# Half of the softmax normalisations moved from GpSimd to ScalarE, with new instruction orders, in an eight-core transformer layer

## The chip, the cores and the metric

The kernel runs on the 8 cores of one Trainium2 chip, four on each of two dies. Each core works alone on its share of the tokens; nothing is exchanged between them. The metric is the device time of the slowest core in microseconds. TensorE is called PE in the rows (PEld is its weight load), VectorE DVE, ScalarE ACT, GpSimd POOL and SyncE SP.

## The reference, cut to what matters

A transformer layer on x of shape (2, 512, 512): layer norm, attention with rotary positions over weights that are given as codes from 0 to 15 and scales for each 128 rows, and a gated feed-forward layer, both added to x.

```python
w = (codes - 8.0) * repeat(scales, 128, axis=0)              # for Q, K, V and O
q, k, v = (layernorm(x) @ w_of(n) for n in "qkv")            # 32 heads of Q, 8 of K and V, 128 wide
k, v = repeat(k, 4, axis=heads), repeat(v, 4, axis=heads)    # after rope(q), rope(k)
scores = q @ k.T * 128 ** -0.5 + causal_mask
x = x + (softmax(scores) @ v) @ w_of("o")
g, u = rms(layernorm(x)) @ gate_w.T, rms(layernorm(x)) @ up_w.T
x = x + (silu(g) * u) @ down_w.T                             # 1792 wide
```

## The kernel before

**Tiling.** A core takes one batch and every fourth of its 512 tokens as queries (128 rows); it computes K and V of all 512 tokens for itself. The loop runs over 8 groups g, each one head of K and V and four heads of Q. Four query tiles n = 0 to 3 of a group each hold 32 tokens of all four heads; tile n sees 128, 256, 384 or 512 keys.

**A group's steps.** SP loads the codes (`load.K`, `.Q`, `.V`, `.O`: 256, 1024, 256 and 1024 KB, `.O` with 1024 KB of scales behind it), each into one of two slots by the group's parity. GpSimd, or ScalarE for V from group 1 on, turns them into f16 (`convert`, lines 419 to 428). TensorE multiplies them with the normed tokens (`project`, line 949), in four blocks of 128 rows for each of K, Q and V. ScalarE takes the first block out of its PSUM bank with the scales applied (`scaled`, 618), VectorE adds the other three to it (`summed`, 756). Two banks serve all projections after group 0, so each product waits until the one before the last is taken out. ScalarE swaps the halves of K and Q (`swap`, 657), GpSimd and VectorE make the rotary products (`cosine`, `sine`, `rope_sum`, 452 to 491). Then for each tile: `scores` (977) on TensorE; `masked` (782) on VectorE adds the mask and finds the lowest value; `exp` (636) on ScalarE with the sum; `recip` (792) on VectorE; `normed` (462) multiplies the tile in place by its row's reciprocal; `turn` (986) on TensorE transposes it; `copy_pt` (643) on ScalarE copies it out. `probs` has three buffers, so `masked` of a tile waits for the `turn` of the tile three before. `values` (1003) multiplies with V (turned by `turn_v`, copied by `copy_v`). Two of the four heads go through weights made by VectorE (`weigh`, 797) and `out` (1018), the other two through `exact`, `o_hi`, `o_lo`, `exact_out`, `scale_exact` and, on GpSimd, `to_own` (598); all end in one bank. In the last group all four heads go through weights. `warm` steps (1059) are matmuls whose result nobody reads, fourteen (`warm.a`) at the start and eight (`warm.z`) near the end of the attention part.

`normed` before is a step of GpSimd for all four tiles; the helper already takes either engine, and has one semaphore for each tile:

```python
            if ops is nc.scalar:
                last = ops.activation(p, p, ACT.Identity, scale=by)
            else:
                last = ops.tensor_scalar(p, p, by, 1.0, ALU.mult, ALU.mult)
            last.then_inc(p_normed[n], 1)
```

**The second layer.** After the last `out`, VectorE norms the sum (`y`, `z`), TensorE turns it, and twelve units of weights are multiplied (`unit`, 1100 and 1112): units 0 and 1 whole, the others each in a high and a low part which ScalarE or VectorE make (`split_hi`, 494; `split_lo`, 503) in three slots. ScalarE does the Silu (744), VectorE the gating (831), TensorE turns the result (`turn_h`, 1138).

**What sets the order.** Each engine runs a list of steps that is written out (lines 95 to 182): name, tile or matrix, and the group behind the `@`. An engine runs its list in order and stops at each semaphore wait, so what stands behind a waiting step waits too. SP's loads wait as follows: a load of K, Q or V for group g waits until the codes of group g - 2 are converted (line 538), a load of O until those of g - 2 are used (535 and 536), and its scales until `scale_exact` of g - 2 is done (543). In the list of before, `load.V@4` is the first that meets a conversion done on ScalarE that is not yet done, and `load.Q@5` stands behind it with `load.O@1` between.

```python
                else:
                    after(sp, code_conv[w], g - 1)
```

## Time and profile before

| | |
|---|---|
| Time, median of 3 runs | 185.62 us (185.46 to 186.21) |
| The profiled execution | 186.22 us, of it 184.1 us span of its slowest core, core 2 |
| Spans of the 8 cores | 179.8 to 184.1 us |
| Mean granted TensorE clock | 0.981 to 1.000 (core 2: 0.991, core 1: 1.000) |
| Bytes moved by core 2 | 42.96 MB, 233 GB/s over the span |
| Attention part | to about 145 us, the second layer after it |

The span runs from the first to the last instruction of a core; the rows are of the slowest core unless they name another. A group's or stretch's busy time is the sum of its instructions' durations where they don't overlap. Matmuls are pipelined: a record of 512 columns lasts 0.38 us but the next starts 0.22 us later, so a busy TensorE is not one at its peak. An idle time is put down to the instruction that released the wait last.

### The profile page before, as it was taken

How to read it: one execution, taken by the hardware profiler on the slowest of the kernel's cores; microseconds unless marked ns; L12 is line 12 of the kernel's file. 1: busy time of each engine (PE TensorE's matmuls, PEld its weight loads, DVE VectorE, ACT ScalarE, POOL GpSimd, SP SyncE). 2: the span in 40 equal slices, each digit the busy share in tenths (PEclk: the TensorE clock that was granted, in tenths of full speed). 3: DMA queues.
4: the chain of work that ended last, by engine and by line, in shares of the span. 5: the costliest groups of instructions: out<-in, count | busy, mean ns of one | idle time of the engine just before them, and what ended most of it. 6: DMA issues, size and time to landing. Idle time of an engine off the chain costs nothing.

```text
span 184.1 us, 3152 instructions; the slowest of 8 cores (179.8 to 184.1 us)
## 1 busy us (share of the span) xinstructions
PE 164.3 (89%) x928; PEld 106.5 (58%) x928; DVE 154.7 (84%) x356; ACT 112.6 (61%) x248; POOL 106.4 (58%) x103
## 2 busy tenths in 40 slices
PE   6865576789899899999989998999999999999993
PEld 6754134236546456666557655865666645888871
DVE  1887998579988999989999997998859997699961
ACT  3154356948868968889757965986766043271810
POOL 2037499838658899979959995879874000000000
PEclk9999999799999999999999999999999999999999
DMA  5899999925999989999649998997792596000001
GB/s 139 231 293 248 318 301 315 345 100 127 341 306 325 333 265 274 340 338 306 253 109 304 308 402 253 306 299 290 228 392 82 199 343 259 0 2 0 0 0 57
DMA packets 8512, 42.96 MB, mean 233 GB/s; under 512 B 944, under 2 KB 1328, under 8 KB 4528
## 3 DMA queue, kind: packets, MB, share of 16 engines
q1 hardware_dynamic: 8496, 42.77, 71.5%
q8 instruction: 7, 0.11, 0.2%
q14 instruction: 9, 0.07, 0.1%
HBM read 42.50 MB, written 0.26 MB: 232 GB/s over the span
## 4 chain that ended last, share of the span: by engine, by line
PE 47%; DMA 12%; DVE 8%; issue 4%; POOL 3%; ACT 0%; DVEq 0%; ACTq 0%
PE bank L1135 11%; DMA codes_in<-qkv_codes 7%; PE bank L1023 6%; PE bank L1015 6%; DMA codes_in<-o_codes 5%; PE bank L983 4%; PE bank L1108 4%; PE bank L974 4%; PE bank L992 3%; PE bank L970 3%; POOL codes L427 2%; PE bank L1035 1%; PE bank L1036 1%; DVE w_lo L508 1%; DVE part L778 1%
## 5 line engine op out<-in xcount | busy, mean ns | idle before, releaser
L974 PE MATMUL bank<-xt_hi,codes 128*128 128x512 f16 x60 | 23.3, 388 | 7.9 <-DVE acc L774 2.4
L470 POOL TENSOR_SCALAR probs<-probs,recips 128x128 f32<-128x128 f32 (+3 forms) x32 | 20.6, 649 | 12.5 <-DVE recips L795 12.2
L778 DVE SCALAR_TENSOR_TENSOR part<-bank,scales_sb,part 128x512 f32<-128x512 f32 x32 | 23.9, 746 | 3.9 <-ACT part L633 2.5
L427 POOL TENSOR_SCALAR codes<-codes_in 128x512 f16<-128x512 int32 (+1 forms) x17 | 20.7, 1220 | 9.0 <-DMA codes_in<-qkv_codes 6.6
L983 PE MATMUL bank<-roped 128*128 128x128 f32 (+3 forms) x64 | 23.4, 457 | 0.1
L974 PE MATMUL bank<-xt_lo,codes 128*128 128x512 f16 x60 | 23.2, 387 | 0.0
L662 ACT ACTIVATE swapped<-acc 64x512 f32<-64x512 f32 x32 | 20.1, 629 | 3.6 <-DVE acc L774 2.7
L640 ACT ACTIVATE probs<-probs,lowest 128x128 f32<-128x128 f32 (+3 forms) x32 | 17.9, 561 | 5.7 <-DVE lowest L788 5.4
L605 POOL TENSOR_TENSOR own<-own,scaled_o 128x512 f32<-128x512 f32 x14 | 20.0, 1426 | 1.9 <-DVE scaled_o L821 1.6
L970 PE MATMUL bank<-xt_hi,codes 128*128 128x128 f16 x128 | 17.3, 220 | 3.5 <-POOL codes L427 1.6
L774 DVE SCALAR_TENSOR_TENSOR part<-bank,scales_sb,part 128x128 f32<-128x128 f32 x64 | 18.0, 342 | 1.9 <-ACT part L630 1.0
L974 PEld LDWEIGHTS bank<-xt_hi,codes 128*128 128x128 f16 x60 | 5.9, 98 | 23.0 <-DVE acc L774 4.7
L1015 PE MATMUL bank<-pt,v_sb 128*128 128x128 f32 (+3 forms) x70 | 18.8, 413 | 0.0
L1023 PE MATMUL bank<-o_weights,o_sb 128*128 128x512 f32 x36 | 18.2, 602 | 0.0
L970 PE MATMUL bank<-xt_lo,codes 128*128 128x128 f16 x128 | 17.2, 219 | 0.0
L970 PEld LDWEIGHTS bank<-xt_hi,codes 128*128 128x128 f16 x128 | 12.3, 98 | 8.0 <-issue 3.1
L1015 PEld LDWEIGHTS bank<-pt,v_sb 128*128 128x128 f32 x70 | 12.3, 190 | 7.4 <-issue 4.4
L788 DVE CUSTOM_DVE_ANT_0 probs<-bank,mask_sb 128x128 f32<-128x128 f32 (+3 forms) x32 | 15.2, 480 | 1.4 <-PE bank L983 1.0
L633 ACT ACTIVATE part<-bank,scales_sb 128x512 f32<-128x512 f32 x16 | 11.0, 685 | 8.1 <-PE bank L974 6.8
L803 DVE SCALAR_TENSOR_TENSOR o_weights<-codes_in,o_scales_sb 128x512 f32<-128x512 int32 x18 | 15.8, 889 | 0.0
L648 ACT ACTIVATE pt<-bank 128x128 f32<-128x128 f32 (+3 forms) x32 | 13.3, 436 | 1.4 <-PE bank L992 1.3
L630 ACT ACTIVATE part<-bank,scales_sb 128x128 f32<-128x128 f32 x32 | 9.1, 371 | 8.0 <-PE bank L970 8.0
(108 smaller groups left out, 389.9 us busy)
## 6 DMA issues: line engine op xcount, KB each, us to landing
codes_in<-qkv_codes SPq DMA_DIRECT2D x8, 1024.0 KB, 9.5
codes_in<-o_codes SPq DMA_DIRECT2D x8, 1024.0 KB, 10.5
o_scales_sb<-o_scales SPq DMA_DIRECT2D x8, 1024.0 KB, 9.9
codes_in<-qkv_codes SPq DMA_DIRECT2D x16, 256.0 KB, 8.6
codes_in<-down_w SPq DMA_DIRECT2D x1, 3584.0 KB, 12.8
gate<-gate_w SPq DMA_DIRECT2D x3, 1024.0 KB, 10.5
up<-up_w SPq DMA_DIRECT2D x3, 1024.0 KB, 13.5
up<-x SPq DMA_DIRECT2D x4, 256.0 KB, 4.0
```

The source lines that it names most:

```text
L427: last = ops.tensor_scalar(dst, src, -8.0, 1.0, ALU.add, ALU.mult)
L470: last = ops.tensor_scalar(p, p, by, 1.0, ALU.mult, ALU.mult)
L605: nc.gpsimd.tensor_tensor(own[:], own[:], scaled_o[:, i % 2], ALU.add).then_inc(own_added, 1)
L662: nc.scalar.activation(swapped[to, w], acc[of, w], ACT.Copy).then_inc(swap_done[w], 1)
L774: last = nc.vector.scalar_tensor_tensor(out=head_of(dst, h), in0=head_of(src[:], h), scalar=by, in1=head_of(so_far, h), op0=ALU.mult, op1= ...
L778: last = nc.vector.scalar_tensor_tensor(out=dst, in0=src[:], scalar=by, in1=so_far, op0=ALU.mult, op1=ALU.add)
L970: last = nc.tensor.matmul(to, wq[:, h, kb], own, start=xx is xt_hi, stop=xx is xt_lo)
L974: last = nc.tensor.matmul(dst[:], wk[:, kb], xx[:, kb], start=xx is xt_hi, stop=xx is xt_lo)
L983: nc.tensor.matmul(s_bank[nn % 2][:, 0:seen(n)], roped[:, g % 2, Q, n * P:(n + 1) * P], roped[:, g % 2, K, 0:seen(n)], start=True, stop=Tr ...
L1015: last = nc.tensor.matmul(to[:, u:end], v_sb[:, t], pt[:, t, u:end], start=t == 0, stop=t == end - 1)
L1023: nc.tensor.matmul(y_bank[:], o_sb[:, g % 2, n * OWN:(n + 1) * OWN], o_weights[:, nn % WEIGHTS], start=nn == 0, stop=g == NKV - 1 and n == ...
L1135: last = nc.tensor.matmul(dst, xx[:, first + k], ww[:, slot, at], start=at_first, stop=at_last)
```

## The change

`normed.2` and `normed.3` of every group leave GpSimd's list and stand in ScalarE's; `normed.0` and `normed.1` stay with GpSimd. All five lists are put into new orders; no function is changed, and the matmuls, loads and all other steps stay on their engines and keep their number. Of the lists, cut:

```diff
 SP_STEPS = in_order("""
-    load_x.0@0 load_x.1@0 load_x.2@0 load_x.3@0 load_small.scales@0 load.K@0 load.Q@0 load.V@0 load.K@2 load.K@1
-    load.Q@1 load_small.rope_k@0 load_small.rope_q@0 load.K@4 load_small.own@0 load_small.mask@0 load.Q@2 load.K@3
-    load.V@1 load.Q@3 load.V@2 load.O@0 load.V@4 load.V@3 load.Q@4 load.O@1 load.Q@5 load.V@5 load.K@5 load.K@6
-    load.Q@6 load.Q@7 load.V@7 load.V@6 load.O@2 load.K@7 load.O@3 load_ffn@2 load.O@4 load_ffn@1 load.O@5 load_ffn@3
-    load.O@6 load.O@7 load_ffn@4""")
+    load_x.0@0 load_x.1@0 load_x.2@0 load_x.3@0 load.K@0 load_small.scales@0 load.Q@0 load.V@0 load_small.rope_k@0
+    load_small.rope_q@0 load.K@1 load.V@2 load.Q@1 load_small.mask@0 load.Q@2 load.V@1 load.K@2 load.O@0 load.Q@3
+    load.K@3 load.K@4 load.Q@4 load.V@4 load.V@3 load_small.own@0 load.O@1 load.K@5 load.Q@5 load.K@6 load.V@5
+    load.K@7 load.O@2 load.Q@6 load.V@7 load.Q@7 load.V@6 load.O@3 load_ffn@2 load.O@4 load.O@5 load_ffn@1 load.O@6
+    load_ffn@4 load.O@7 load_ffn@3""")
 POOL_STEPS = in_order("""
-    center_x.2@0 convert.K@0 convert.Q@0 convert.V@0 convert.K@1 convert.K@2 convert.Q@1 cosine.K@0 cosine.Q@0
-    sine.K@0 rope_sum.K@0 cosine.K@1 convert.K@3 convert.Q@2 normed.0@0 sine.K@1 normed.1@0 cosine.Q@1 rope_sum.K@1
-    normed.2@0 normed.3@0 cosine.K@2 convert.K@4 convert.Q@3 cosine.Q@2 normed.0@1 sine.K@2 rope_sum.K@2 normed.1@1
-    normed.2@1 convert.Q@4 cosine.K@3 convert.Q@5 normed.3@1 sine.K@3 normed.0@2 rope_sum.K@3 to_own.0@0 convert.K@5
-    cosine.Q@3 cosine.K@4 normed.1@2 normed.2@2 to_own.1@0 convert.K@6 sine.K@4 normed.3@2 to_own.0@1 rope_sum.K@4
-    cosine.Q@4 convert.K@7 normed.0@3 normed.1@3 normed.2@3 convert.Q@6 to_own.1@1 convert.Q@7 sine.K@5 normed.3@3
-    normed.0@4 cosine.K@5 cosine.Q@5 normed.2@4 normed.1@4 rope_sum.K@5 to_own.0@2 to_own.1@2 cosine.Q@6 normed.3@4
-    normed.0@5 sine.K@6 to_own.0@3 cosine.K@6 rope_sum.K@6 normed.1@5 normed.2@5 cosine.K@7 normed.3@5 to_own.1@3
-    sine.K@7 normed.0@6 to_own.0@4 cosine.Q@7 normed.1@6 rope_sum.K@7 normed.2@6 normed.3@6 to_own.1@4 normed.0@7
-    to_own.0@5 to_own.1@5 normed.2@7 normed.1@7 normed.3@7 to_own.0@6 to_own.1@6""")
+    center_x.2@0 convert.K@0 convert.Q@0 convert.V@0 cosine.K@0 sine.K@0 rope_sum.K@0 convert.K@1 cosine.Q@0
+    convert.Q@1 convert.K@2 convert.Q@2 normed.0@0 cosine.K@1 normed.1@0 cosine.Q@1 sine.K@1 rope_sum.K@1 convert.Q@3
+    sine.K@2 convert.K@3 cosine.Q@2 normed.0@1 normed.1@1 cosine.K@2 rope_sum.K@2 convert.Q@4 convert.K@4 sine.K@3
+    cosine.K@3 convert.K@5 cosine.Q@3 normed.0@2 to_own.0@0 normed.1@2 rope_sum.K@3 cosine.K@4 to_own.1@0 convert.Q@5
+    sine.K@4 cosine.Q@4 convert.K@6 normed.0@3 normed.1@3 to_own.0@1 rope_sum.K@4 convert.Q@6 to_own.1@1 cosine.K@5
+    sine.K@5 normed.0@4 convert.K@7 rope_sum.K@5 normed.1@4 cosine.Q@5 cosine.K@6 to_own.0@2 convert.Q@7 to_own.1@2
+    normed.0@5 sine.K@6 cosine.Q@6 normed.1@5 rope_sum.K@6 cosine.K@7 to_own.0@3 to_own.1@3 to_own.0@4 sine.K@7
+    normed.0@6 cosine.Q@7 normed.1@6 rope_sum.K@7 to_own.1@4 normed.0@7 to_own.0@5 to_own.1@5 normed.1@7 to_own.0@6
+    to_own.1@6""")
 ACT_STEPS = in_order("""
-    root_x.0@0 root_x.1@0 root_x.2@0 x_hi.0@0 x_hi.1@0 root_x.3@0 x_hi.2@0 x_hi.3@0 scaled.K0@0 scaled.Q0@0
-    scaled.V0@0 swap.Q@0 scaled.K0@1 swap.K@0 scaled.Q0@1 exp.0@0 convert.V@1 swap.K@1 scaled.V0@1 copy_v@0 exp.1@0
-    swap.Q@1 exp.2@0 scaled.K0@2 copy_pt.0@0 exp.3@0 convert.V@2 scaled.Q0@2 copy_pt.1@0 swap.K@2 copy_pt.2@0
-    copy_pt.3@0 scaled.V0@2 convert.V@3 swap.Q@2 exp.0@1 exp.1@1 exact@0 o_hi@0 copy_o.1@0 scaled.K0@3 exp.2@1
-    copy_v@1 scaled.Q0@3 copy_pt.0@1 copy_pt.1@1 swap.K@3 convert.V@4 copy_pt.2@1 scaled.V0@3 exp.3@1 swap.Q@3 exp.0@2
...
-    copy_v@7 copy_pt.0@7 copy_pt.1@7 copy_pt.2@7 split_hi.4@0 copy_pt.3@7 copy_o.0@7 copy_o.1@7 table.Sqrt@0 z.hi@0
-    y.root@0 table.Silu@0 silu.0@0 h_hi.0@0 silu.1@0 split_hi.6@0 split_hi.7@0 silu.2@0 h_hi.1@0 h_hi.2@0 silu.3@0
-    split_hi.10@0 y.keep@0 split_hi.11@0 h_hi.3@0""")
+    root_x.0@0 root_x.1@0 x_hi.0@0 root_x.2@0 root_x.3@0 x_hi.1@0 x_hi.2@0 x_hi.3@0 scaled.K0@0 scaled.Q0@0 swap.K@0
+    scaled.V0@0 swap.Q@0 scaled.K0@1 scaled.Q0@1 exp.0@0 copy_v@0 exp.1@0 convert.V@1 scaled.V0@1 swap.Q@1 exp.2@0
+    swap.K@1 scaled.K0@2 convert.V@2 normed.2@0 copy_pt.0@0 exact@0 scaled.Q0@2 exp.3@0 copy_pt.1@0 copy_pt.2@0
+    normed.3@0 swap.K@2 scaled.V0@2 exp.0@1 exp.1@1 copy_pt.3@0 swap.Q@2 scaled.K0@3 copy_v@1 o_hi@0 exp.2@1
+    copy_pt.0@1 copy_o.1@0 convert.V@3 scaled.Q0@3 swap.K@3 normed.2@1 exact@1 copy_pt.1@1 copy_pt.2@1 exp.3@1
+    scaled.V0@3 normed.3@1 exp.0@2 copy_pt.3@1 convert.V@4 exp.1@2 exp.2@2 swap.Q@3 o_hi@1 copy_o.1@1 scaled.K0@4
+    convert.V@5 exp.3@2 copy_v@2 normed.3@2 copy_pt.0@2 scaled.Q0@4 copy_pt.1@2 normed.2@2 copy_pt.2@2 copy_pt.3@2
+    exact@2 scaled.V0@4 swap.K@4 exp.0@3 swap.Q@4 scaled.K0@5 exp.1@3 o_hi@2 exp.2@3 copy_v@3 copy_pt.0@3 copy_o.1@2
+    normed.2@3 copy_pt.1@3 scaled.Q0@5 exp.3@3 convert.V@6 swap.K@5 exp.0@4 normed.3@3 scaled.V0@5 copy_pt.2@3 exp.1@4
+    copy_pt.3@3 swap.Q@5 convert.V@7 scaled.K0@6 exact@3 exp.2@4 copy_o.1@3 o_hi@3 copy_v@4 scaled.Q0@6 copy_pt.0@4
+    copy_pt.1@4 normed.2@4 exp.3@4 copy_pt.2@4 swap.K@6 normed.3@4 scaled.V0@6 exp.0@5 exact@4 copy_pt.3@4 swap.Q@6
+    exp.1@5 exp.2@5 scaled.K0@7 exp.3@5 o_hi@4 copy_v@5 copy_pt.0@5 copy_o.1@4 normed.2@5 scaled.Q0@7 normed.3@5
+    copy_pt.1@5 exact@5 copy_pt.2@5 copy_pt.3@5 swap.K@7 exp.0@6 exp.1@6 swap.Q@7 scaled.V0@7 exp.2@6 copy_o.1@5
+    o_hi@5 copy_v@6 normed.2@6 exp.3@6 copy_pt.0@6 copy_pt.1@6 normed.3@6 copy_pt.2@6 copy_pt.3@6 exp.0@7 exp.1@7
+    exact@6 exp.2@7 copy_o.1@6 o_hi@6 normed.2@7 copy_v@7 exp.3@7 copy_pt.0@7 normed.3@7 copy_pt.1@7 copy_pt.2@7
+    copy_pt.3@7 copy_o.0@7 copy_o.1@7 z.hi@0 table.Sqrt@0 split_hi.4@0 y.root@0 table.Silu@0 silu.0@0 y.keep@0
+    silu.1@0 split_hi.6@0 h_hi.0@0 split_hi.7@0 silu.2@0 h_hi.1@0 silu.3@0 h_hi.2@0 split_hi.10@0 split_hi.11@0
+    h_hi.3@0""")
 DVE_STEPS = in_order("""
...
-    summed.Q2@0 summed.V1@0 summed.Q3@0 summed.V2@0 summed.V3@0 sine.Q@0 summed.K1@1 summed.K2@1 summed.K3@1
-    rope_sum.Q@0 summed.Q1@1 masked.0@0 summed.Q2@1 recip.0@0 summed.Q3@1 masked.1@0 masked.2@0 summed.V1@1 recip.1@0
-    summed.V2@1 summed.V3@1 masked.3@0 summed.K1@2 recip.2@0 summed.K2@2 sine.Q@1 summed.K3@2 recip.3@0 rope_sum.Q@1
-    summed.Q1@2 summed.Q2@2 summed.Q3@2 masked.0@1 weigh.0@0 summed.V1@2 masked.1@1 summed.V2@2 sine.Q@2 recip.0@1
-    weigh.1@0 summed.V3@2 o_lo@0 masked.2@1 summed.K1@3 summed.K2@3 rope_sum.Q@2 summed.K3@3 recip.1@1 masked.3@1
...
-    split_hi.2@0 weigh.0@7 weigh.1@7 weigh.2@7 weigh.3@7 split_lo.2@0 y.stats@0 y.center@0 split_lo.4@0 split_hi.3@0
-    y.var@0 z.lo@0 split_lo.3@0 y.rstd@0 gated.0@0 split_hi.5@0 split_lo.5@0 h_lo.0@0 gated.1@0 split_lo.6@0
-    split_lo.7@0 gated.2@0 split_hi.8@0 h_lo.1@0 split_lo.8@0 split_hi.9@0 split_lo.9@0 h_lo.2@0 gated.3@0
-    split_lo.10@0 h_lo.3@0 split_lo.11@0 result@0""")
...
+    summed.Q2@0 summed.V1@0 summed.Q3@0 summed.V2@0 summed.V3@0 sine.Q@0 summed.K1@1 summed.K2@1 rope_sum.Q@0
+    summed.K3@1 masked.0@0 masked.1@0 summed.Q1@1 summed.Q2@1 recip.0@0 summed.Q3@1 masked.2@0 summed.V1@1 summed.V2@1
+    summed.V3@1 sine.Q@1 recip.1@0 recip.2@0 summed.K1@2 summed.K2@2 masked.3@0 summed.K3@2 rope_sum.Q@1 summed.Q1@2
+    recip.3@0 summed.Q2@2 summed.Q3@2 masked.0@1 masked.1@1 summed.V1@2 summed.V2@2 weigh.0@0 summed.V3@2 sine.Q@2
+    recip.0@1 rope_sum.Q@2 recip.1@1 masked.2@1 summed.K1@3 summed.K2@3 o_lo@0 summed.K3@3 masked.3@1 recip.2@1
+    summed.Q1@3 summed.Q2@3 masked.0@2 summed.Q3@3 scale_exact.0@0 recip.3@1 masked.1@2 summed.V1@3 summed.V2@3
+    scale_exact.1@0 masked.2@2 recip.0@2 weigh.1@0 weigh.0@1 summed.V3@3 masked.3@2 recip.1@2 recip.2@2 o_lo@1
+    summed.K1@4 summed.K2@4 recip.3@2 sine.Q@3 summed.K3@4 rope_sum.Q@3 scale_exact.0@1 summed.Q1@4 summed.Q2@4
...
+    weigh.1@6 scale_exact.1@6 split_hi.3@0 weigh.0@7 weigh.1@7 weigh.2@7 weigh.3@7 split_hi.2@0 y.stats@0 y.center@0
+    split_lo.2@0 y.var@0 z.lo@0 split_lo.3@0 y.rstd@0 gated.0@0 split_lo.4@0 split_hi.5@0 split_lo.5@0 gated.1@0
+    split_lo.6@0 h_lo.0@0 split_lo.7@0 split_hi.8@0 gated.2@0 split_lo.8@0 h_lo.1@0 split_hi.9@0 split_lo.9@0
+    gated.3@0 h_lo.2@0 split_lo.10@0 h_lo.3@0 split_lo.11@0 result@0""")
 PE_STEPS = in_order("""
...
-    project.K0@1 project.K1@1 project.K2@1 turn_v@0 project.K3@1 project.Q0@1 project.Q1@1 project.Q2@1 scores.0@0
-    scores.1@0 project.Q3@1 scores.2@0 project.V0@1 project.V1@1 project.V2@1 scores.3@0 project.V3@1 turn.0@0
-    turn.1@0 project.K0@2 project.K1@2 project.K2@2 project.K3@2 project.Q0@2 turn.2@0 project.Q1@2 project.Q2@2
-    scores.0@1 scores.1@1 turn.3@0 project.Q3@2 turn_v@1 project.V0@2 project.V1@2 project.V2@2 values.1@0
-    project.V3@2 project.K0@3 scores.2@1 turn.0@1 project.K1@3 project.K2@3 scores.3@1 project.K3@3 project.Q0@3
-    exact_out.0@0 scores.0@2 project.Q1@3 turn.1@1 project.Q2@3 scores.1@2 turn.2@1 project.Q3@3 out.0@0 project.V0@3
...
-    values.0@7 values.1@7 own@0 out.0@7 out.1@7 out.2@7 out.3@7 warm.z@6 warm.z@5 warm.z@4 warm.z@0 warm.z@1 warm.z@7
-    warm.z@2 warm.z@3 z.turn@0 unit.0@0 unit.1@0 unit.2@0 turn_h.0@0 unit.3@0 unit.4@0 unit.5@0 turn_h.1@0 unit.6@0
-    turn_h.2@0 unit.7@0 unit.8@0 unit.9@0 turn_h.3@0 unit.10@0 unit.11@0""")
...
+    project.Q2@1 scores.2@0 project.Q3@1 scores.3@0 project.V0@1 project.V1@1 project.V2@1 turn.0@0 project.V3@1
+    project.K0@2 project.K1@2 project.K2@2 turn.1@0 project.K3@2 turn.2@0 project.Q0@2 project.Q1@2 project.Q2@2
+    scores.0@1 project.Q3@2 scores.1@1 project.V0@2 turn.3@0 project.V1@2 project.V2@2 turn_v@1 scores.2@1
+    project.V3@2 project.K0@3 values.1@0 project.K1@3 project.K2@3 turn.0@1 scores.3@1 project.K3@3 project.Q0@3
+    turn.1@1 exact_out.0@0 project.Q1@3 scores.0@2 project.Q2@3 scores.1@2 project.Q3@3 turn.2@1 project.V0@3
+    scores.2@2 turn_v@2 project.V1@3 exact_out.1@0 project.V2@3 turn.3@1 project.V3@3 scores.3@2 values.1@1 turn.0@2
+    project.K0@4 project.K1@4 project.K2@4 out.0@0 project.K3@4 project.Q0@4 exact_out.0@1 turn.1@2 project.Q1@4
...
+    turn.2@7 out.1@6 turn.3@7 values.0@7 values.1@7 own@0 out.0@7 out.1@7 out.2@7 out.3@7 warm.z@1 warm.z@7 warm.z@2
+    warm.z@3 z.turn@0 unit.0@0 unit.1@0 unit.2@0 unit.3@0 turn_h.0@0 unit.4@0 unit.5@0 turn_h.1@0 unit.6@0 unit.7@0
+    turn_h.2@0 unit.8@0 unit.9@0 turn_h.3@0 unit.10@0 unit.11@0""")
```

## Rows read from the trace of the kernel before

**Rows 1.** The page's busy time of each engine, share of the span, and instructions.
```profile
PE 164.3 (89%) x928; PEld 106.5 (58%) x928; DVE 154.7 (84%) x356; ACT 112.6 (61%) x248; POOL 106.4 (58%) x103
```

**Rows 2.** Stretches of core 2: us, busy (x instructions) by engine, PEclk, DMA share, GB/s.
```profile
13.30:35.00 21.70, 13.84 (x105) 7.42 (x106) 17.22 (x45) 12.32 (x26) 16.90 (x14) 0.98 0.98 299
35.00:65.00 30.00, 26.78 (x160) 14.70 (x158) 25.76 (x71) 23.27 (x55) 21.38 (x20) 0.96 0.81 260
65.00:110.00 45.00, 44.13 (x265) 27.12 (x264) 43.58 (x114) 35.39 (x84) 40.93 (x38) 1.00 0.90 291
110.00:140.00 30.00, 29.41 (x152) 19.21 (x152) 24.66 (x67) 21.44 (x51) 24.07 (x24) 1.00 0.85 289
```

**Rows 3.** Waits of the whole span: us in total, times, longest.
```profile
POOL probs L470 <- DVE recips L795: 12.2, 10, 2.1
...
PEld bank L974 <- ACT part L633: 3.4, 4, 1.5
...
PEld bank L992 <- POOL probs L470: 2.7, 7, 0.8
```

**Rows 4.** Groups by line and shape, GpSimd and ScalarE: busy, mean ns, idle before.
```profile
L470 POOL TENSOR_SCALAR probs<-probs,recips 128x512 f32<-128x512 f32 x8 | 6.7, 842 | 1.6 <-DVE recips L795 1.6
...
L470 POOL TENSOR_SCALAR probs<-probs,recips 128x384 f32<-128x384 f32 x8 | 5.0, 627 | 2.6 <-DVE recips L795 2.6
...
L640 ACT ACTIVATE probs<-probs,lowest 128x512 f32<-128x512 f32 x8 | 5.8, 729 | 1.5 <-DVE lowest L788 1.5
L640 ACT ACTIVATE probs<-probs,lowest 128x384 f32<-128x384 f32 x8 | 4.9, 614 | 1.6 <-DVE lowest L788 1.6
...
L648 ACT ACTIVATE pt<-bank 128x512 f32<-128x512 f32 x8 | 4.7, 592 | 0.2 <-PE bank L992 0.2
```

**Rows 5.** Timeline of TensorE, 26 to 34 us: start, us, instruction [idle before].
```profile
26.24 0.22 PE L970 MATMUL bank<-xt_hi,codes 128*128 128x128 f16 x1 [0.37 <-DVE part L778]
...
31.89 0.39 PE L974 MATMUL bank<-xt_hi,codes 128*128 128x512 f16 x1 [1.02 <-ACT codes L425]
...
33.91 0.45 PE L974 MATMUL bank<-xt_hi,codes 128*128 128x512 f16 x1 [0.98 <-ACT part L633]
```

**Rows 6.** Timeline of ScalarE, 31 to 40 us.
```profile
31.21 0.63 ACT L425 ACTIVATE codes<-codes_in 128x512 f16<-128x512 int32 x1 [0.90 <-DMA codes_in<-qkv_codes]
31.86 1.28 ACT L662 ACTIVATE swapped<-acc 64x512 f32<-64x512 f32 x2
...
39.74 0.62 ACT L425 ACTIVATE codes<-codes_in 128x512 f16<-128x512 int32 x1
```

**Rows 7.** Waits of SP's queue: us in total, times, longest.
```profile
SPq L541 <- ACT codes L425: 17.8, 3, 15.2
```

**Rows 8.** Stretches of 5 us on core 2, from 35 to 45 us.
```profile
35.00:40.00 5.00, 4.51 (x14) 1.48 (x13) 2.93 (x8) 3.53 (x9) 2.94 (x3) 0.75 0.58 226
40.00:45.00 5.00, 4.35 (x46) 3.26 (x45) 4.75 (x13) 3.78 (x10) 3.36 (x4) 1.00 0.27 50
```

**Rows 9.** The chain that ended last: start, us, piece.
```profile
47.15 13.69 DMA codes_in<-qkv_codes
...
145.44 1.78 PE bank L1061 x16
```

**Rows 10.** Timeline of GpSimd, 20 to 29 us.
```profile
20.76 1.90 POOL L427 TENSOR_SCALAR codes<-codes_in 128x2048 f16<-128x2048 int32 x1 [3.18 <-DMA codes_in<-qkv_codes]
```

**Rows 11.** The weighing on VectorE: its group, and one beside an idle GpSimd.
```profile
L803 DVE SCALAR_TENSOR_TENSOR o_weights<-codes_in,o_scales_sb 128x512 f32<-128x512 int32 x18 | 15.8, 889 | 0.0
...
49.92 0.66 DVE L803 SCALAR_TENSOR_TENSOR o_weights<-codes_in,o_scales_sb 128x512 f32<-128x512 int32 x1
```

**Rows 12.** A stretch of core 5, 20 to 25 us.
```profile
20.00:25.00 5.00, 3.91 (x11) 1.08 (x11) 3.87 (x9) 3.12 (x5) 2.73 (x2) 0.66 1.00 306
```

**Rows 13.** Second layer: timeline of VectorE at 155 us and TensorE at 157 us.
```profile
155.24 0.75 DVE L836 SCALAR_TENSOR_TENSOR h_sb<-bank,rstd,act_g 128x512 f32<-128x512 f32 x1 [0.76 <-ACT act_g L749]
...
157.69 0.49 PE L1143 MATMUL bank<-ident,h_sb 128*128 128x128 f32 x3
```

70 lines of the change are left out of this document (29 added, 41 removed).

## The prediction

> **What bounds the kernel now.** I read the page's busy shares first, then the stretches, because a share of the span mixes stages. By the busy shares [rows 1] TensorE is the fullest engine, with VectorE behind it. By the stretches [rows 2] the attention part has two halves. From 65 to 140 us TensorE is busy 44.13 of 45 and 29.41 of 30 us, and from 65 to 110 VectorE is busy 43.58 of 45: there both are full, and a freer GpSimd brings nothing by itself. From 13.3 to 65 us TensorE is idle 21.7 - 13.84 = 7.9 and 30 - 26.78 = 3.2 us, 11.1 together. What the change can gain by order lies there. ScalarE has 45 - 35.39 = 9.6 and 30 - 21.44 = 8.6 us free from 65 on, 18.2 in all; it is not full, but it empties the banks of the projections, so it stands ahead of TensorE.
>
> The waits [rows 3] say who held TensorE: ScalarE's eviction of line 633 for 3.4 us in 4 cases, the normalised probabilities of line 470 for 2.7 us in 7. GpSimd's own wait for the reciprocals, 12.2 us in 10 cases by the same view, cost nearly nothing, because GpSimd had nobody behind it in a hurry.
>
> **The change, part by part.** *The move of 16 instructions.* GpSimd gives up eight normalisations of 384 columns (627 ns) and eight of 512 (842 ns) [rows 4]: 8 x 0.627 + 8 x 0.842 = 11.8 us. On ScalarE the trace has no such instruction. Its nearest is the exp on the same tile, in place, with a scalar for each row: 614 and 729 ns [rows 4], so 8 x 0.614 + 8 x 0.729 = 10.7 us. The copy of 512 columns, 592 ns, is the bound from below. I take 10.7, as the exp has the same source, target and width. It goes into the 18.2 us that ScalarE has free from 65 us on and some before. It costs only where an eviction, a swap or a copy of transposed probabilities stands behind it: from 0 to all of 10.7 us. In the new program three of the sixteen stand directly before an eviction (normed.3@3, normed.3@4 and normed.2@5), 3 x 0.67 = 2.0 us, and TensorE has a second bank for the projections; I take half of that, +1.0 us.
>
> *The waits that move along.* GpSimd waited 2.6 + 1.6 = 4.2 us for the reciprocals of these two tiles [rows 4]. ScalarE now waits there, with copies and evictions queued behind. The new program puts at least one other instruction between exp and normalisation, mostly two or more; the tightest is group 2, where exp.3, copy_v and normed.3 follow one another while VectorE does two sums of K@4 ahead of recip.3. Bounds 0 and 4.2; I take +0.5. The 2.7 us that TensorE waited for line 470 I leave as they are.
>
> *V of group 1 earlier.* TensorE stood idle 1.02 us before 31.89 [rows 5], for ScalarE's conversion at 31.21, which waited for its DMA [rows 6]. SP now issues load.V@1 ahead of K@2, K@3, K@4 and own, which all stood ahead of it. Its place in bytes falls from 7.1 to 6.3 MB; at 0.299 MB per us [rows 2] that is 2.7 us, more than the wait. Table load, exp and the copy of V stand before it on ScalarE, so the gain has little to spare: 0 to -1.0, I take -1.0.
>
> *Eviction before swap.* After that conversion ScalarE did the swap of K, 1.28 us [rows 6], and only then scaled.V0@1, and TensorE stood 0.98 us [rows 5]. In the new program scaled.V0@1 follows the conversion at once. With some of the eviction still seen, -0.7 us (0 to -1.0).
>
> *The hole in the DMA.* SP stood 15.2 us at one place [rows 7], because load.V@4 waits for the conversion of V@2, which ScalarE did at 39.74 [rows 6]; the moved data fell to 226 and 50 GB/s [rows 8]. Against 299 that lacks 5 x 0.073 + 5 x 0.249 = 1.6 MB, 5.4 us of transfer. Now V@2 is loaded right behind K@1, and K@3, K@4, Q@4 are queued ahead of V@4. On GpSimd convert.Q@3 stands after rope_sum.K@1, not behind normed.3@0 and convert.K@4, so load.Q@5, which was issued at 47.15 and took 13.69 us in the chain that ended last [rows 9], goes out some 4 to 6 us sooner. TensorE can use this only up to its 3.2 us of idle time from 35 to 65 us, and VectorE, free 30 - 25.76 = 4.2 us there, has to keep up. Bounds 0 and -3.2; I take a third, -1.0.
>
> *What is given back.* load.V@2 waits for the conversion of V@0, near 16 us, and load.Q@1 stands behind it. Q@1 was in at 20.76 [rows 10]. Issued at about 16.6 instead of 12, with 1.3 MB to move, it lands near 22.5 to 24.5, while GpSimd does cosine, sine and sum of K@0, which are now put first. Converted in 1.9 us it is ready at 25.3 to 26.4, where TensorE took it at 26.24 [rows 5]. +0.3 us (0 to +1.0). The rope sum of K@0 comes some 5 us sooner, but Q's rope then sets the scores, about 1 us sooner; no more gain is counted.
>
> *Collisions.* VectorE's weighing took 889 ns on the mean and 0.66 us when GpSimd was idle [rows 11]: 18 x 0.23 = 4.1 us lost over 103 us of GpSimd's work. Taking 11.8 us of that away returns at most 0.5; I take -0.3. The Trainium skill (SBUF — State Buffer, section on the two separate sides) calls the port pair of VectorE and GpSimd an exclusive lock and ScalarE's port its own; by it the whole 0.5 comes back; by that, the trace's 0.66 us against 889 ns agrees.
>
> *TensorE's clock.* After the idle time near 31 and 33 us the granted clock was 0.75 from 35 to 40 us [rows 8]: between the two levels of 1.2 and 2.4 GHz, and 5 x 0.25 = 1.25 us lost. If two of these gaps go, so may the fall. I take -0.8 (0 to -1.25). On core 5 the clock fell elsewhere, 0.66 from 20 to 25 us [rows 12]. The Trainium skill (TensorE: Matmul & The Clock Gate, Part 1) says that the throttled state is the default and that where it falls varies from run to run; by that this term would be 0 and the sum 0.8 us more.
>
> *The warming matmuls.* Eight pairs that keep TensorE running while VectorE norms took 1.78 us in the chain [rows 9], 0.22 each. Four of them now stand ahead of group 7's last products, where TensorE is nearly full: 0 to +0.9; I take +0.3, as that end is a chain of waits on ScalarE and VectorE.
>
> *The second layer.* Its program changes too: Sqrt's table after z.hi, unit 3 before turn_h.0, y.keep early. gated.0 waited 0.76 us for the Silu at 155.24, and the transposes of its result ran at 157.69 [rows 13]; in the new order they follow unit 3, some 3 us later, which covers the later table loads. The last weights to arrive are now load_ffn@3, issued behind O@7. TensorE stays full there: 0, and up to +1 if this cover fails.
>
> **The sum.** +1.0 + 0.5 - 1.0 - 0.7 - 1.0 + 0.3 - 0.3 - 0.8 + 0.3 + 0 = -1.7 us. The profiled execution took 186.22 us (span 184.1 and 2.1 around it), so it would take 184.5; it lies 0.6 above the median of 185.62, so I give 183.9.
>
> **The rivals.**
> *ScalarE becomes the queue.* Price: the 10.7 us of instructions and 4.2 us of waits on the engine that frees the banks, 14.9 in all. The gains less the loss above are -3.2 us, so this decides from 3.2 / 14.9 = 21% passed on to TensorE. With 25% (+3.7), half of the three front gains (-1.35), +0.3, +0.3, -0.3 and no clock: +2.65, so 188.3 us. For: ScalarE rises to (92.4 + 10.7) / 126.7 = 81% of the stretch, and its evictions already hold TensorE up [rows 3]. Against: it has 18.2 us free, and GpSimd's waits never reached TensorE in full.
> *The front gains find VectorE full.* What is won before 65 us is waited for again from 65 to 110 us, where VectorE has 1.4 us free. Nothing but small terms is left: 185.4 us. For: both engines are full there. Against: their work there is fixed, and starting sooner shifts all of it.
> *The hole closes wholly.* The 3.2 us are all taken instead of 1.0, the full 1.25 of the clock, and the new waits do not show (1.5 less): 186.22 - 1.7 - 2.2 - 0.45 - 1.5, less the 0.6 to the median: 179.8 us.
> That the change does not do what it says is no rival: the helper of line 462 takes the engine as its argument and has the branch for ScalarE, and the program lists name the new engine.
>
> **How the numbers follow.** Forecast 0.38, ScalarE as the queue 0.25, VectorE full 0.20, hole closed 0.17. The range runs from 180.3 to 188.1, which leaves out the outer half of the first and of the last rival. The forecast's own range is 182.3 to 185.3. About 0.5%, 0.9 us, is what a measurement of this kernel can tell from no change. Faster takes the forecast but for its upper edge and the closed hole, 0.54; the same takes VectorE full and that edge, 0.21; slower is ScalarE as the queue, 0.25.
>
> **What would show it.** Right: line 470 on ScalarE 16 times at 0.6 to 0.75 us; no DMA share under 0.7 near 40 us; SP's wait on ScalarE's conversion under 8 us; TensorE idle under 10 us from 13.3 to 65 us; project.Q0@1 no later than 26.6 us. Wrong: TensorE waiting more than 6 us for lines 630 and 633; ScalarE waiting over 4 us for reciprocals; TensorE idle over 4 us from 65 to 140 us where it was 1.5.

## The result, and the profile after

| | before | after |
|---|---|---|
| Median of 4 runs each, taken together | 185.54 us (184.18 to 186.21) | 188.14 us (187.29 to 188.99) |
| Ratio to before, 95% interval | | 1.0143 [1.01, 1.0186] |
| The profiled execution, and the span of its slowest core | 186.22, 184.1 us (core 2) | 187.29, 185.1 us (core 3) |
| Spans of the 8 cores | 179.8 to 184.1 us | 182.0 to 185.1 us |

The change made the kernel 2.6 us slower; 1.7 us faster was forecast. The median lies just above the range too (188.1). Medians are of all runs; ratios leave out runs in which the cores of one die are over 1% behind at a lower granted clock, or that lie over 1.5% above the fastest of the same kernel. Below, line numbers of after are one higher than those of before (428 for 427, 471 for 470), except 469, which is the ScalarE branch of the same helper.

The page's busy times, and the four stretches of core 3 (columns as in [rows 2]):

```profile
PE 165.5 (89%) x928; PEld 106.4 (57%) x928; DVE 156.2 (84%) x356; ACT 120.7 (65%) x264; POOL 94.6 (51%) x87
```

```profile
13.30:35.00 21.70, 15.39 (x118) 8.44 (x115) 18.08 (x44) 10.86 (x25) 12.49 (x10) 0.92 0.77 235
35.00:65.00 30.00, 26.23 (x159) 14.40 (x160) 27.39 (x72) 26.17 (x61) 22.68 (x22) 1.00 0.82 279
65.00:110.00 45.00, 43.95 (x262) 26.98 (x262) 43.07 (x115) 38.46 (x90) 34.24 (x30) 1.00 0.76 269
110.00:140.00 30.00, 29.90 (x158) 19.32 (x157) 24.45 (x66) 22.70 (x57) 21.43 (x18) 1.00 0.95 316
```

ScalarE has 16 instructions more and GpSimd 16 fewer [rows 1], and TensorE stays full from 65 us on [rows 2]. What has changed for the worse is in the first stretch: DMA share 0.77 and 235 GB/s, where before had 0.98 and 299. The moved instructions themselves, by line and shape, are as costed (629 and 724 ns, forecast 614 and 729 from [rows 4]):

```profile
L469 ACT ACTIVATE probs<-probs,recips 128x512 f32<-128x512 f32 x8 | 5.8, 724 | 1.8 <-DVE recips L796 1.5
...
L469 ACT ACTIVATE probs<-probs,recips 128x384 f32<-128x384 f32 x8 | 5.0, 629 | 0.0
```

The waits of core 3, whole span (us in total, times, longest), against [rows 3, 7]:

```profile
POOL probs L471 <- DVE recips L796: 15.5, 9, 3.6
...
PEld bank L975 <- ACT part L634: 4.0, 7, 1.3
PE bank L971 <- POOL codes L428: 3.8, 2, 2.0
...
PEld bank L993 <- POOL probs L471: 1.6, 5, 0.5
ACT probs L469 <- DVE recips L796: 1.5, 3, 0.7
```

```profile
SPq L542 <- ACT codes L426: 5.9, 2, 4.0
```

The last line is the old hole's wait, 17.8 us before. Of TensorE's two waits for the codes of line 428 the first, 1.8 us for Q of group 0, was there before too (1.6 us on core 2); the second, 2.0 us, is new. Four views of core 3 show it. SyncE's timeline, then its DMA share in stretches of 2 us:

```profile
7.87 11.22 SPq L542 DMA_DIRECT2D codes_in<-qkv_codes  x3
19.14 0.43 SPq L559 DMA_DIRECT2D mask_sb<-mask  x1
```

```profile
15.00:17.00 2.00, 0.52 (x10) 0.53 (x11) 1.52 (x3) 0.09 (x1) 1.92 (x2) 1.00 0.23 86
17.00:19.00 2.00, 2.00 (x25) 2.00 (x23) 1.36 (x4) 1.82 (x6) 1.23 (x2) 0.58 0.13 11
19.00:21.00 2.00, 2.00 (x9) 0.68 (x7) 1.63 (x6) 1.27 (x2) 1.42 (x2) 0.56 0.44 128
```

GpSimd's and TensorE's timelines:

```profile
14.52 2.59 POOL L428 TENSOR_SCALAR codes<-codes_in 128x2048 f16<-128x2048 int32 x2 [2.85 <-DMA codes_in<-qkv_codes]
...
26.50 1.90 POOL L428 TENSOR_SCALAR codes<-codes_in 128x2048 f16<-128x2048 int32 x1 [2.06 <-PE bank L975]
```

```profile
28.45 0.23 PE L971 MATMUL bank<-xt_hi,codes 128*128 128x128 f16 x1 [2.01 <-POOL codes L428]
...
33.60 0.39 PE L975 MATMUL bank<-xt_hi,codes 128*128 128x512 f16 x1 [0.23 <-ACT codes L426]
```

The three issues K@1, V@2 and Q@1 take SyncE from 7.87 to 19.09 us, because V@2 waits for V@0's conversion, which ends at 14.52 + 2.59 = 17.1. In that time the DMA engines run dry: shares 0.23 and 0.13. (The queue stands on every core, and from 15 to 17 us the share is 0.14 to 0.31 on all eight; from 17 to 19 us it is 0.13 on core 3, but 0.75 and 0.72 on cores 2 and 4.) Q@1 is in at 26.5, its conversion takes 1.9, and project.Q0@1 starts at 28.45 after 2.01 us of idle time; on core 2 of before it started at 26.24 [rows 5]. (The wait at 26.50 is put down to TensorE, which had long been done; it was the transfer. Cores 0, 5 and 7 show theirs as the DMA.) The second TensorE row is project.V0@1: its wait is down from 1.02 us [rows 5] to 0.23, and the 0.98 us behind it is gone. So the two gains came, behind a larger loss. The old hole is filled, as stretches of 5 us show against [rows 8], yet TensorE is busy less there (core 3):

```profile
35.00:40.00 5.00, 3.52 (x14) 1.09 (x15) 3.75 (x8) 4.88 (x10) 3.32 (x5) 1.00 0.97 342
40.00:45.00 5.00, 3.74 (x40) 2.58 (x40) 4.93 (x12) 4.17 (x12) 4.77 (x4) 1.00 0.98 305
```

**One reading for all cores.** The metric is the slowest of eight. I read for each core, from TensorE's timeline, when project.Q0@1 starts, and subtract it from the core's span; "rest" is what remains behind it. Mean of the 8 cores of one profiled execution, in brackets the lowest and highest, in us. "Ratio" is of the timed runs; e-numbers are the experiments below.

| | project.Q0@1 starts | rest | ratio [95%] |
|---|---|---|---|
| before | 26.14 (25.16 to 26.92) | 155.35 (153.78 to 157.86) | |
| after | 26.71 (25.45 to 28.45) | 156.72 (156.11 to 157.81) | 1.0143 [1.01, 1.0186] |
| e1: Q@1 first | 26.30 (25.46 to 27.38) | 156.69 (156.62 to 156.78) | 1.0001 [0.9975, 1.0027] |
| e5: e1, warming steps back | 26.16 (24.92 to 27.22) | 156.51 (156.44 to 156.67) | 0.9983 [0.9953, 1.0014] |
| e6: e1, short normalisation | 26.11 (25.29 to 26.95) | 156.23 (156.18 to 156.27) | 1.0002 [0.9971, 1.0032] |
| e8: e1, evictions first | 26.31 (25.83 to 27.02) | 157.46 (157.35 to 157.55) | 1.0056 [1.0028, 1.0084] |
| e13: e5, recip.1@0 early | 26.36 (25.64 to 27.31) | 157.45 (156.76 to 158.50) | 1.005 [1.0026, 1.0074] |
| e15: e1, short sine | 25.88 (24.96 to 27.14) | 155.71 (155.30 to 156.08) | 0.9946 [0.9921, 0.9971] |
| e9: before, Q@1 late | 27.06 (26.41 to 27.80) | 156.90 (154.71 to 158.92) | 1.0164 [1.0123, 1.0204] |
| e10: before, V@1 and eviction | 26.12 (25.17 to 26.81) | 155.31 (154.42 to 156.33) | 0.9999 [0.997, 1.0028] |
| e11: before, hole filled | 25.68 (24.99 to 26.86) | 155.78 (154.44 to 158.96) | 1.0014 [0.9981, 1.0046] |
| e12: before, short normalisation | 26.05 (25.47 to 27.00) | 155.38 (154.23 to 156.60) | 1.0009 [0.9961, 1.0058] |
| e14: before, short sine | 25.79 (24.96 to 26.99) | 155.80 (153.31 to 158.66) | 0.998 [0.9943, 1.0016] |

Two things stand out. In e1 the rest is the same on all cores within 0.16 us, so a core ends as late as its Q0@1 starts. In before it spreads over 4.1 us, and its mean is 1.3 us shorter.

These are single executions. The timed runs list the span of every core, and say the same: averaged over the runs, the mean of the eight spans is 181.5 us in before, 184.0 in after and 183.0 in e1, and the longest of the eight is 183.7, 186.1 and 183.8 (17 runs of before, timed beside e1, 4 and 12). So e1 has taken back all of the loss on the slowest core, and on the mean core only 1.0 of 2.5 us.

The rest can be cut in three by two more events in TensorE's timeline, the first matmul of project.Q0@2 and the first of unit 0. Means of the 8 cores, us:

| | Q0@1 to Q0@2 | Q0@2 to unit 0 | unit 0 to the end |
|---|---|---|---|
| before | 13.1 (12.1 to 14.6) | 106.1 | 36.2 |
| e1 | 12.4 (12.41 to 12.43) | 108.1 | 36.2 |
| e10 | 13.3 (13.0 to 14.5) | 105.8 | 36.2 |
| e11 | 13.8 (12.6 to 15.7) | 105.8 | 36.2 |

The second layer took the same time in all four. (The new orders have one more transpose, turn.2@0, ahead of Q0@2.)

### The profile page after: what moved, and what is told of

Read it like the earlier page. It is cut to its first block, busy times and chain, and to the rows that moved or that the text cites. A ratio compares the mean times of both kernels' runs of the same rounds, so it can differ in the third digit from the quotient of the medians.

```text
span 185.1 us, 3152 instructions; the slowest of 8 cores (182.0 to 185.1 us)
## 1 busy us (share of the span) xinstructions
PE 165.5 (89%) x928; PEld 106.4 (57%) x928; DVE 156.2 (84%) x356; ACT 120.7 (65%) x264; POOL 94.6 (51%) x87
## 4 chain that ended last, share of the span: by engine, by line
PE 66%; DVE 11%; ACT 7%; DMA 6%; issue 5%; POOL 2%; SPq 1%; DVEq 0%; ACTq 0%; POOLq 0%
PE bank L1136 11%; PE bank L975 10%; PE bank L1016 8%; PE bank L1024 8%; PE bank L984 7%; PE bank L971 6%; DMA codes_in<-qkv_codes 6%; PE bank L993 4%; PE bank L1109 4%; DVE part L779 3%; POOL codes L428 2%; DVE acc L779 2%; ACT swapped L663 2%; PE bank L1036 2%; PE bank L1037 2%
## 5 line engine op out<-in xcount | busy, mean ns | idle before, releaser
L428 POOL TENSOR_SCALAR codes<-codes_in 128x512 f16<-128x512 int32 (+1 forms) x17 | 21.7, 1276 | 10.2 <-PE bank L971 4.1
L971 PE MATMUL bank<-xt_hi,codes 128*128 128x128 f16 x128 | 18.2, 226 | 5.4 <-POOL codes L428 3.8
L984 PE MATMUL bank<-roped 128*128 128x128 f32 (+3 forms) x64 | 22.3, 446 | 0.4 <-issue 0.3
L971 PEld LDWEIGHTS bank<-xt_hi,codes 128*128 128x128 f16 x128 | 12.6, 101 | 10.3 <-POOL codes L428 4.4
L971 PE MATMUL bank<-xt_lo,codes 128*128 128x128 f16 x128 | 18.2, 225 | 0.0
L471 POOL TENSOR_SCALAR probs<-probs,recips 128x128 f32<-128x128 f32 (+1 forms) x16 | 10.1, 634 | 15.7 <-DVE recips L796 15.5
L804 DVE SCALAR_TENSOR_TENSOR o_weights<-codes_in,o_scales_sb 128x512 f32<-128x512 int32 x18 | 14.3, 811 | 0.0
L993 PE MATMUL bank<-ident,probs 128*128 128x128 f32 x80 | 13.9, 276 | 0.1
## 6 DMA issues: line engine op xcount, KB each, us to landing
up<-up_w SPq DMA_DIRECT2D x3, 1024.0 KB, 12.4
```

What stands on the lines that cost most here:

```text
L428: last = ops.tensor_scalar(dst, src, -8.0, 1.0, ALU.add, ALU.mult)
L971: last = nc.tensor.matmul(to, wq[:, h, kb], own, start=xx is xt_hi, stop=xx is xt_lo)
L984: nc.tensor.matmul(s_bank[nn % 2][:, 0:seen(n)], roped[:, g % 2, Q, n * P:(n + 1) * P], roped[:, g % 2, K, 0:seen(n)], start=True, stop=Tr ...
L993: last = nc.tensor.transpose(dst[:, at], probs[:, (TT * g + n) % SM_BUFS, at], ident[:])
```

## The experiments

Each was timed in several rounds beside the kernel before. Edits are to the instruction lists, shown cut.

**e1: Q@1 first.** The kernel after, with

```diff
-    load.K@1 load.V@2 load.Q@1
+    load.K@1 load.Q@1 load.V@2
```

> The changed kernel with one load moved: load.Q@1 ahead of load.V@2, so that it no longer stands behind the conversion of V@0. Theory A (the loss is made in the front: Q@1 arrives late, on core 1 TensorE stood 1.97 us for its conversion and GpSimd's later steps slid with it): the wait ahead of project.Q0@1 falls from 2.0 to under 0.5 us, and the time from 188.1 to 186.1 or less, a ratio of 1.003 to the kernel before. Theory B (the loss is made by ScalarE as a queue all along the attention part): the wait goes but the time stays within 0.7 us of 188.1.

185.96 us (185.43 to 186.33), as theory A said: the loss in the metric, 188.14 - 185.96 = 2.2 us by the medians and 2.6 us by the ratios, is the place of one load. GpSimd's timeline on core 5, the slowest, shows no wait for the transfer, TensorE waits 0.49 us where it was 2.01, and the DMA share from 15 to 17 us is 1.05 where after had 0.23:

```profile
25.10 2.22 POOL L428 TENSOR_SCALAR codes<-codes_in 128x2048 f16<-128x2048 int32 x1
```

```profile
27.38 0.23 PE L971 MATMUL bank<-xt_hi,codes 128*128 128x128 f16 x1 [0.49 <-POOL codes L428]
```

```profile
15.00:17.00 2.00, 0.37 (x4) 0.38 (x5) 1.25 (x2) 0.00 (x0) 1.92 (x2) 0.74 1.05 326
```

**e9: Q@1 late in the old orders.** The mirror of e1, the kernel before with

```diff
-    load.Q@1 load_small.rope_k@0 load_small.rope_q@0 load.K@4 ... load.Q@3 load.V@2
+    load_small.rope_k@0 load_small.rope_q@0 load.V@2 load.Q@1 load.K@4 ... load.Q@3
```

> The kernel before with load.V@2 and load.Q@1 issued in this order behind the two rope loads, so that Q@1 stands behind a load that waits for the conversion of V@0 (near 16 us), as in after; nothing else changes. Theory (this one place costs 2.2 us whatever the other orders are): Q@1 issued at about 16.6 us instead of 12, TensorE's project.Q0@1 1.5 to 3 us later, and 1.3 to 2.7 us over before, 186.9 to 188.4. Rival (the loss came only in the new orders, as there the rope of K@0 and other steps of GpSimd stand ahead of the conversion of Q@1): within 0.6 us of before.

188.86 us, ratio 1.0164. The rival fails, and the theory has the sign, with the time a little above its range; but project.Q0@1 starts only 0.9 us later on the mean (27.06 against 26.14), not 1.5 to 3. The other 1.5 us lie behind it, in the rest. One wait there is seen on core 1, the slowest: GpSimd waits 5.54 us for Q@1, then TensorE 1.12 us for its codes and later 1.34 us for a rope sum, since here the rope of K@0 stands behind that conversion. The wait for the rope sum is 1.15 to 2.17 us on all eight cores of e9; before shows one of 0.96 to 1.16 us on cores 1, 4 and 5, and none over 0.3 us on the others.

```profile
25.43 1.90 POOL L427 TENSOR_SCALAR codes<-codes_in 128x2048 f16<-128x2048 int32 x1 [5.54 <-DMA codes_in<-qkv_codes]
```

```profile
27.38 0.23 PE L970 MATMUL bank<-xt_hi,codes 128*128 128x128 f16 x1 [1.12 <-POOL codes L427]
...
32.84 1.65 PE L983 MATMUL bank<-roped 128*128 128x128 f32 x4 [1.34 <-POOL roped L491]
```

**e2, e3, e4: parts of the change alone.** e2 is after with the whole load list of before; e3 is after with the 16 normalisations put back on GpSimd, in places that I chose; e4 is before with the 16 on ScalarE, about two steps ahead of their copies.

> The changed kernel with the whole list of loads of the kernel before. Theory A: like the run with Q@1 first, 186.1 us or less, if nothing else of the new list of loads matters; 187 if closing the hole in the DMA near 40 us had been worth its 1 us. Theory B: 187.5 to 188.5.

216.08 us, ratio 1.1616 [1.1561, 1.167]. Missed widely. The new orders need their own load list: ScalarE meets steps whose data come late, here the O codes of the first group, with everything behind them waiting.

```profile
PEld bank L975 <- ACT part L634: 18.8, 8, 14.4
...
ACT o_exact L683 <- DMA codes_in<-o_codes: 14.5, 1, 14.5
```

> The changed kernel with the 16 normalisations back on GpSimd, each behind the GpSimd step that TensorE or VectorE needs ahead of it. Theory B: ScalarE's busy time falls by 10 us, TensorE waits less for lines 631 and 634, and the time falls by 1.5 us or more, to 186.6. Theory A: within 0.5 us of 188.1, as the front is unchanged.

198.83 us, ratio 1.068 [1.0629, 1.0732]. Missed by both theories. GpSimd waits 23.0 us for reciprocals, and now TensorE waits behind it:

```profile
POOL probs L470 <- DVE recips L795: 23.0, 14, 4.1
...
PEld bank L992 <- POOL probs L470: 8.0, 5, 4.3
```

> The kernel before with only the 16 normalisations on ScalarE, each some two steps ahead of the copy of its transposed tile. Theory B: 1.5 to 3 us slower than the kernel before, 187 to 188.5. Theory A: 0 to 0.5 us slower, 185.5 to 186.

193.76 us, ratio 1.0429 [1.038, 1.0477]. Missed by both theories. The move alone, in the old orders and at my places, costs 8 us, mostly by TensorE's wait for ScalarE's normalisation:

```profile
PEld bank L993 <- ACT probs L469: 7.8, 9, 2.3
```

e3 and e4 price my placements as much as the engine. What they show is that the place of a step that waits matters more than its 0.6 to 0.8 us.

**e6 and e12: the price of the normalisations.** In e1 and in before,

```diff
-            p = probs[:, nn % SM_BUFS, 0:seen(n)]
+            p = probs[:, nn % SM_BUFS, 0:1 if n > 1 else seen(n)]
```

> The kernel of e1 with ScalarE's normalisation of tiles 2 and 3 cut to their first column; it leaves out the division of the other columns of those two tiles. The 16 instructions stay with their waits and places, but each takes some 0.2 us instead of 0.6 to 0.75, so 10.7 us become about 3.5. Theory (the instruction time on ScalarE mostly lies beside TensorE's work, and +1.0 was its price): 1 to 1.5 us less than e1, so 184.5 to 185. Rival 1 (ScalarE is the queue and passes on a quarter or more of it): 2 us or more less, 184 or below. Rival 2 (hidden wholly): within 0.5 us of e1.

185.5 us. The 16 instructions go from 629 and 724 to 301 ns, 10.8 to 4.8 us:

```profile
L469 ACT ACTIVATE probs<-probs,recips 128x1 f32<-128x1 f32 x16 | 4.8, 301 | 2.2 <-DVE recips L796 1.9
```

The ratio does not tell it from e1; the rest, being so even, does: 156.69 to 156.23. 0.46 of 6.0 us is passed on, so all 10.8 us would be worth some 0.8 (an estimate, in proportion). Rival 2 holds by its bound, and my +1.0 was near.

> The kernel before with GpSimd's normalisation of tiles 2 and 3 cut to the first column; it leaves out the division of the other columns of those two tiles. The 16 instructions of 0.63 and 0.84 us keep their waits and places. This prices what the change can at best take off GpSimd. Theory (GpSimd's instruction time reaches TensorE only by the 2.7 us it waited for normalised probabilities, and VectorE loses 0.3 us in collisions): 0.5 to 1.5 us less than before, 184.1 to 185.1. Rival 1 (hidden wholly): within 0.5 us. Rival 2 (GpSimd held more back than its waits show): 2 us less or more.

Ratio 1.0009, but it rests on five of the twelve runs: the other seven are longer, with the same mean granted clock (0.99), and the median of all twelve is 187.41 us, 1.7 us above that of before. The 16 instructions took 358 ns each, so 11.8 - 5.7 = 6.1 us came off GpSimd, and by either figure nothing off the kernel. Nearest is rival 1, that GpSimd's time was hidden; that it is exactly 0 can't be said, nor why over half the runs are longer. Part of the time went into waiting: GpSimd's waits for reciprocals rose to 16.6 us from 12.2 [rows 3].

**e5: the warming steps back.** e1 with `warm.z@6 warm.z@5 warm.z@4 warm.z@0` behind `out.3@7`.

> The kernel of e1 (after, with load.Q@1 ahead of load.V@2), and the four warming steps z@6, z@5, z@4 and z@0 back behind out.3@7, where before had them. Theory (the warming pairs ahead of group 7's last products displace nothing that counts, as TensorE waits there for ScalarE and VectorE anyway): 185.96, between -0.4 and +0.4 us. Rival (each moved pair is paid for, 0.22 us, four of them, the term of +0.3 in my sum or up to 0.9): 185.1 to 185.7.

185.65 us, which lies in the ranges of both, and the ratios do not part them. The rest, even in both kernels, falls by 0.18 us, so the term was some +0.2.

**e10: the two front gains alone.** The kernel before with

```diff
-    load.K@4 load_small.own@0 load_small.mask@0 load.Q@2 load.K@3 load.V@1
+    load.V@1 load.K@4 load_small.own@0 load_small.mask@0 load.Q@2 load.K@3
-    convert.V@1 swap.K@1 scaled.V0@1
+    convert.V@1 scaled.V0@1 swap.K@1
```

> The kernel before with load.V@1 ahead of load.K@4 and with scaled.V0@1 ahead of swap.K@1, the two front gains of my prediction (-1.0 and -0.7) without the rest of the change. Theory 1 (the terms were right and were eaten by new waits elsewhere in the new orders): 183.6 to 184.6. Theory 2 (what is won before 35 us is waited for again where VectorE is full, from 65 us on): within 0.6 us of before, with 1 us or more less idle time of TensorE from 26 to 35 us.

185.68 us, ratio 0.9999. TensorE's timeline on core 6 tells where the gain went: the waits for ScalarE near 32 and 34 us are gone, and some 3 us later TensorE waits for the normalised probabilities, which GpSimd now reaches behind a conversion whose data (K@3) come later.

```profile
32.51 0.39 PE L974 MATMUL bank<-xt_hi,codes 128*128 128x512 f16 x1 [0.63 <-DVE acc L774]
...
36.48 0.44 PE L992 MATMUL bank<-ident,probs 128*128 128x128 f32 x2 [1.36 <-POOL probs L470]
```

The time is that of theory 2, its reason is not: the gain is lost before 37 us, not behind 65. All eight cores show it: neither wait for ScalarE near 32 and 34 us is left, TensorE waits 0.90 to 1.37 us for the probabilities near 36 us, and Q0@1 to Q0@2 takes 13.3 us on the mean, where it took 13.1.

**e7 and e11: the hole.** The kernel before with (e7, then e11)

```diff
-    load.O@0 load.V@4 load.V@3 load.Q@4 load.O@1 load.Q@5
+    load.O@0 load.Q@4 load.O@1 load.V@4 load.V@3 load.Q@5
+    load.O@0 load.V@3 load.Q@4 load.V@4 load.O@1 load.Q@5
```

> The kernel before with load.Q@4 and load.O@1 taken ahead of load.V@4, so that SP has 2.0 MB to issue before it meets ScalarE's late conversion of V@2; nothing else changes. My prediction put 1.0 us on the closed hole (0 to 3.2). Theory now (TensorE's idle time from 35 to 65 us did not fall in after although the hole near 40 us was filled, so those bytes were not what TensorE waited for): within 0.5 us of before, 185.2 to 186.1. Rival (the hole was worth what I said): 184.6 or below. In both the DMA share from 40 to 45 us rises from 0.27 to over 0.7.

195.26 us, ratio 1.0508 [1.0459, 1.0557]. Missed by both, and no test of the hole. My edit put V@3 behind the late V@4, and ScalarE waited for it:

```profile
53.35 0.63 ACT L425 ACTIVATE codes<-codes_in 128x512 f16<-128x512 int32 x1 [7.42 <-DMA codes_in<-qkv_codes]
```

> The kernel before with load.V@3 and load.Q@4 taken ahead of load.V@4, and load.O@1 left behind it. In e7 load.V@3 was pushed behind the late load.V@4 and 2 MB more, and ScalarE waited 7.4 us for it, so that test of the hole was spoilt; here no load comes later but V@4 and those after it by the 3.4 us that Q@4 takes, and the hole of 5.4 us is mostly filled. Theory (those bytes are not what TensorE waits for): within 0.6 us of before, 185.0 to 186.3. Rival (my term of -1.0, up to -3.2): 184.7 or below. A third way (V@4 and O@1 are now what is late): over 186.6.

185.91 us, ratio 1.0014, as the theory said. The hole is filled (DMA share 1.00, 316 GB/s from 40 to 45 us, where [rows 8] had 0.27 and 50) and nothing is gained. TensorE's busy time in those 5 us is 4.35 us in both. The hole was deep only on the slowest core, besides: on the other seven cores of before the share from 40 to 45 us is 0.72 to 1.01, and TensorE is busy for 4.26 to 4.65 us. The profiled slowest core of e11:

```profile
40.00:45.00 5.00, 4.35 (x47) 3.33 (x46) 4.75 (x13) 3.78 (x10) 3.36 (x4) 1.00 1.00 316
```

**e8 and e13: two attempts at a faster version.** e8 is e1 with `scaled.K0@2` ahead of `swap.K@1` and `exact@0` behind `scaled.Q0@2`; e13 is e5 with `recip.1@0` ahead of `masked.2@0`.

> The kernel of e1 with scaled.K0@2 ahead of swap.K@1, and exact@0 behind scaled.Q0@2, on ScalarE. In after TensorE stood 0.76 us at 38.5 us for the eviction of K0@2, which came after the swap of K@1 (1.3 us). Theory (the 1 to 1.5 us of idle time that the new orders have gained from 35 to 45 us are ScalarE's order, evictions behind other work): 0.5 to 1.3 us less than e1, 184.7 to 185.5. Rival (what is won there is waited for again from 65 us on, where VectorE is full): within 0.4 us of e1.

186.6 us; the rest is 0.8 us longer. Both expectations missed. On core 4 the wait has moved to the copy of probabilities:

```profile
39.48 0.52 PE L993 MATMUL bank<-ident,probs 128*128 128x128 f32 x3 [1.10 <-ACT pt L649]
```

> The kernel of e5 with recip.1@0 ahead of masked.2@0 on VectorE. In e1 GpSimd waited 3.75 us for this reciprocal at 36.5 us, with the rope of K@1 and the conversion of Q@3 queued behind it. Theory 1 (this wait is what takes the front gains back): 0.5 to 1.5 us less than e5, 184.2 to 185.2. Theory 2 (VectorE's work from 65 us on sets the end): within 0.5 us of e5, with GpSimd's wait there gone.

186.84 us. Both expectations missed. GpSimd's 3.75 us wait is gone, and it waits 2.08 us for ScalarE's swap instead; the rest is 0.9 us longer than in e5. About 0.4 of it is not the edit's: in this execution cores 4 to 7 had a granted clock of 0.89 to 0.91 from 150 to 160 us, in the second layer, and cores 0 to 3 had 1.00. On cores 0 to 3 alone the rest is 157.0 us (156.8 to 157.4), 0.5 longer than in e5. Why it is longer stays open. Core 3, then core 4, then GpSimd on core 7, the slowest:

```profile
150.00:160.00 10.00, 10.00 (x40) 6.97 (x39) 8.10 (x7) 4.59 (x8) 0.00 (x0) 1.00 0.17 56
150.00:160.00 10.00, 10.00 (x33) 6.58 (x32) 7.79 (x7) 4.54 (x7) 0.00 (x0) 0.89 0.49 168
```

```profile
32.89 0.48 POOL L471 TENSOR_SCALAR probs<-probs,recips 128x256 f32<-128x256 f32 x1
...
36.69 1.27 POOL L460 TENSOR_TENSOR swapped<-swapped,rope_k_sb 128x512 f32<-128x512 f32 x1 [2.08 <-ACT swapped L663]
```

**e14 and e15: is VectorE the bound?** In before and in e1, the operands of Q's sine product cut to one of four tiles.

```diff
-                half, table = all_heads(swapped[:, Q]), rope_of_q(1)
+                half, table = all_heads(swapped[:, Q])[:, 0:1], rope_of_q(1)[:, 0:1]
```

> The kernel before with VectorE's product of Q's swapped half with the sine cut to the first of four query tiles; it leaves out that product for tiles 1 to 3. Eight instructions of 0.73 us become some 0.2 us, 4 us of VectorE, of which 2.5 to 3 us lie behind 65 us. Theory 2 (VectorE sets the end): 2 to 4 us less than before, 181.7 to 183.7. Theory 1 (it does not; single waits in front do): within 1 us of before, 184.7 to 185.9.

185.63 us, ratio 0.998, as theory 1 said. The eight instructions took 350 ns each, 2.8 us in all, where on core 2 of before they took 875 ns, 7.0 us; on its other cores it was 6.1 to 7.2, so 3.3 to 4.4 us came off VectorE. Core 2 of before, then core 5 of e14:

```profile
L459 DVE TENSOR_TENSOR swapped<-swapped,rope_q_sb 128x512 f32<-128x512 f32 x8 | 7.0, 875 | 0.0
```

```profile
L459 DVE TENSOR_TENSOR swapped<-swapped,rope_q_sb 128x128 f32<-128x128 f32 x8 | 2.8, 350 | 0.2 <-DMA rope_q_sb<-rope_q 0.2
```

> The kernel of e1 with the same cut as e14; it leaves out the same product for tiles 1 to 3. Theory 2 (VectorE sets the end in the new orders too): 2 to 4 us less than e1, 182 to 184, and at least as much gained as in e14. Theory 1: within 1 us of e1, 185 to 186.

184.61 us, between the two ranges: 1.35 us less than e1 by the medians, 1.0 by the ratios and by the rest. Here too cores 4 to 7 had a granted clock of 0.91 from 150 to 160 us and cores 0 to 3 had 1.00; on cores 0 to 3 the rest is 155.4 us, 1.3 less than in e1. VectorE was relieved of 6.2 - 2.7 = 3.5 us. So VectorE does not set the end of before, and passes on a third or so in the new orders. Theory 1 holds in the old orders; in the new ones neither does.

No version beats before measurably. e5 is the best whole one at 0.9983 [0.9953, 1.0014], which is no difference that can be told.

## Why the prediction was wrong

**What is given back: the step that failed first.** It put Q@1 behind load.V@2 at +0.3 us, at most +1.0; it measured 2.2 by the medians and 2.6 by the ratios (after against e1), and 3.0 in the old orders (e9), where 1.5 of it came behind Q0@1. The mechanism was right, and the mean lay within the bounds: over the eight cores Q0@1 starts 0.6 us later than in before. Two things were wrong. First, I took the times of one core, while the metric takes the worst: on cores 2 and 4 of after GpSimd waits for nothing and Q0@1 starts at 25.45 and 25.79; on core 3 it starts at 28.45. Second, I set the issue at 16.6 us and 1.3 MB behind it, and did not ask what the DMA engines do until then. On core 3 V@0's conversion ended at 17.1, Q@1's issue at 19.09, and Q@1 was in at 26.5, not by 24.5, as the engines had run dry. I closed one hole in the DMA and did not see the change open another.

**The gains of the first half: the step that failed next.** V@1 earlier (-1.0) and eviction before swap (-0.7) did what was said in the trace of after, but e10 shows them worth nothing in the old orders: the next wait, for probabilities, takes them. In the new orders Q0@2 follows Q0@1 0.6 us sooner, and the 2.0 us lost behind it take more than that back. They were also read off the slowest core of before, whose 1.02 and 0.98 us [rows 5] are the largest: cores 1, 5 and 7 of the same execution show neither, and on the other four they are 0.18 to 0.76 and 0.28 to 0.86. The hole (-1.0) was worth nothing (e11), though closing it came as forecast, and it too was a hole of that core.

**Collisions (-0.3)**: in after VectorE's weighing took 811 to 817 ns on all cores, in before 874 to 891, so 18 x 0.07 = 1.3 us came back to VectorE. Whether the kernel got any of it no run shows. e12 is no test of it: its weighing took 870 to 1000 ns.

**The clock (-0.8)**: by [rows 2] before lost 21.7 x 0.02 + 30 x 0.04 = 1.6 us on its slowest core, after 21.7 x 0.08 + 0 = 1.7. The slowest core's fall was at 35 us in before and is at 17 us in after, the granted 0.58 and 0.56 shown above, and is as large; the mean granted clock of the eight cores is 0.990 before and 0.992 after. The term was 0. The Trainium skill (TensorE: Matmul & The Clock Gate, Part 1) calls the throttled state the default and says that the point where it changes varies from run to run; the trace agrees in so far as the place differs from core to core of one execution: cores 2 and 4 of after had 1.000 throughout.

**ScalarE (+1.0), the waits that move along (+0.5), the warming steps (+0.3)** were near: some 0.8 by e6; ScalarE waits 1.5 us for reciprocals and TensorE 1.6 instead of 2.7 us for GpSimd's probabilities; 0.2 by e5. The second layer (0) was right: 36.2 us from the first matmul of unit 0 to the end, before and after.

**The sum.** Without the given-back term my sum was -2.0 us. e1, which is the change without that term, measured 0 by the ratio (1.0001; the medians are 0.4 apart): a mean rest that is 1.3 us longer, on cores so even that the slowest ends no later than that of before. My sum had no such term. The three parts of the rest say where the 1.3 us lie: up to Q0@2 the new orders are 0.6 us shorter, from there to unit 0 they are 2.0 us longer, and the second layer is equal. Of the 2.0 us TensorE is idle for 0.8 (4.0 us against 3.2) and busy for the other 1.2. A part is seen from 35 to 45 us, where TensorE is busy 3.54 + 3.53 us on core 5 of e1 and core 2 of before had 4.51 + 4.35 [rows 8], part of the latter at a lower clock. The two attempts to mend it there (e8, e13) made it longer. Its cause stays open; that VectorE has a part in it is what e15 suggests.

**The rivals.** ScalarE as the queue gave nearly the right time (188.3), by luck: some 8% is passed on (0.46 of 6.0 us), not 25%. VectorE full fails in the old orders (e14, e10); in the new ones, which it was about, e15 shows VectorE passing on a third, so it may hold in part. The hole closed wholly fails by e11. The rival that happened, a load held behind another load's wait, stood in the text as a term of the sum and had no case of its own.

**What was to show it.** Line 469 16 times at 0.63 and 0.72, no DMA share under 0.7 from 35 to 45 us, SyncE's wait 5.9 us: as said. TensorE's idle time from 13.3 to 65 us is 6.3 + 3.8 = 10.1, not under 10; and project.Q0@1 starts at 28.45, not by 26.6: the line that gave the failure away. TensorE's idle time from 65 to 140 us is 1.05 + 0.10 = 1.2 us, where it was 1.5.

## What to carry to other kernels

When a load is moved behind one that waits for a buffer, work out for how long the queue stands and what the DMA engines have left to move in that time; the load that the full engine needs next must never stand there. When the metric is the slowest of many cores, look at the same event on all of them before pricing a gap: one that only the slowest core shows is not a gain of its full size. And once a wait near the start is gone, name the next wait behind it; in e10 it came within 3 us and took all of the gain.

## What the runs showed of the hardware

**The cores differ at the start and need not differ after it.** One program on eight cores starts project.Q0@1 over 1.9 us (25.46 to 27.38 in e1), and what follows can be equal within 0.16 us. Before spreads over 4.1 us there: that order is faster on the mean and no faster on the worst core.

**Here a full DMA queue was worth nothing by itself.** 0.27 or 1.00 of DMA share in the same 5 us left TensorE at 4.35 us busy (e11); 4 us at 0.23 and 0.13 on core 3, ahead of the one load that TensorE needed next, cost 2.2 us; on cores 2 and 4, whose share was back at 0.75 and 0.72 from 17 to 19 us, GpSimd waited for nothing.
